# A small vision tower on one core: head norms one step later in the layer stage, and rank-major first maps with one-hot row tiles in the last stage

## The chip, the core and the metric

The kernel runs on one core of a Trainium2 chip. A core has five engines that run in parallel and meet at semaphores: TensorE (PE; matrix products and their weight loads, PEld), VectorE (DVE), ScalarE (ACT), GpSimd (POOL) and SyncE (SP, which issues the DMAs). Each engine works through its own list of instructions in order. The metric is the device time of one execution in microseconds, lower is better.

## The reference

64 images of 64 patches go through a patch projection, an attention block, a quantised feed-forward block, and then through the two parts that the change touches:

```python
# layer stage, twice: global heads, then local heads, on the output of a layer norm
q, k = rope(q, BASE), rope(k, BASE)
q, k = qk_norm(q), qk_norm(k)      # x * rsqrt(mean(x * x) + eps) per head of 16
probs = softmax(where(mask, q k^T / sqrt(HD), -1e30)); x = x + merge_heads(probs v) @ wo

# last stage, per row of a layer norm's output
d2 = x2 + p2[None, :] - 2.0 * (xf @ prototypes.T)          # 32 prototypes
w = softmax(-sqrt(max(d2, 0)) / t); topw, topi = top_k(w, 2); topw /= sum(topw)
for tslot in range(2):                                      # rank 16, 256 in, 256 out
    h = einsum('nri,ni->nr', B[idx], xf)
    y = einsum('nor,nr->no', A[idx], h) + bias[idx]
    out = out + wt * y
```

## The kernel before

The 4096 rows lie in 32 tiles of 128 rows (two images each), all of them in the chip's memory from start to end. The stages run one after the other. Inside a stage each engine has a function `step(t, ...)` that names, in a fixed order, the operations that it does in step t and for which tile: `scale_heads(t - 3)` works on the tile that entered three steps ago. `over` (L54) writes the first eight steps of a pass out one by one, loops over the rest four at a time, and then writes `DEPTH` more steps for the drain. So every engine's order is written by hand, a pipeline over tiles, and semaphores hold an operation until its inputs are there and its buffers are free. Most buffers are double: `s` and `1 - s` name the halves.

The layer stage (`layer_phase`, L639) sends 64 tiles through: 32 of the global pass, then 32 of the local one. A tile goes through layer norm (`front` on DVE and POOL, `normalise` on DVE), transpose and copy (`transpose_x`, `keep_xT`), projection into q, k and v (`project`), rotation (`rope`, whose product is L1002), squares of the rotated values (`square` on ACT, L863), their sums per head (`sum_squares` on DVE, L1015), a first guess of the inverse roots by logarithm and exponential (`guess_norms` on ACT), a correction (`head_norms` on POOL), the scaling (`scale_heads` on DVE), transposes (`transpose_qk`, `keep_qkT`), scores, exponentials (`exponent`), the value product and the denominators (`mix`), the inversion (`invert`, `divide`), the output projection (`output`) and the residual (`residual`, L1044). `transpose_x` and `transpose_qk` share one bank of PSUM, `xq`, and so wait for each other's copies. On VectorE a step runs residual, normalise, front, scale_heads, rope, sum_squares, divide. On ScalarE guess_norms is the last of a step, behind square.

The last stage (`experts_phase`, L1492) sends 32 tiles through. `turn_x` and `keep_x` transpose the normalised rows, `compare` gives the dots with the prototypes (L1582), `first_maps` the products with all 32 first maps of rank 16 (L1588: 512 columns move past the transposed rows), `choose` and `weigh` on DVE pick the best two and write their shares into a row of 32 (`shares`, L1756 to L1761), and multiply the maps' outputs by them (`low`, L1764). `turn_low` transposes those 512 columns in four blocks (L1595) and the shares (L1597), ACT copies both, `second` multiplies by the second maps (L1603) and by the bias (L1604), `finish` (L1771) adds the rows, and SP writes the tile out. A matmul of 32-bit values runs as two passes, a transpose as one.

Of the kernel before, what the change touches and what calls it, by code (L numbers as in the profile page):

```python
# [11 lines left out]
ALU = mybir.AluOpType  # L12
# [41 lines left out]
def over(eng, step, counts, depth, peel, unroll=2):  # L54
# [6 lines left out]
    def single(t):  # L61
        step(t, t // 2, t % 2, lambda lag: lag <= t < total + lag, lambda lag: t - lag >= first)

    done = 0
    for kind, count in enumerate(counts):
        for t in range(done, done + peel):
            single(t)
        with eng.Fori((done + peel) // unroll, (done + count) // unroll) as turn:
            for u in range(unroll):
                step(unroll * turn + u, unroll // 2 * turn + u // 2, u % 2, lambda lag: True, lambda lag: kind == 1)  # L70
        done += count
# [568 lines left out]
def layer_phase(nc, keep, tables, ahead):  # L640
# [9 lines left out]
    DEPTH, PEEL = 7, 8  # L650
    K_STEP = P + HD
    with ExitStack() as ctx:
# [24 lines left out]
        v_rows = sb("v_rows", [P, 2, GROUPS * HD])  # L677
# [63 lines left out]
        def _(pe):  # L741
# [20 lines left out]
            def transpose_qk(n, s):  # L762
                wait_for(pe, scaled, SCALED * (n + 1))
                wait_for(pe, xt_ready, upto_last(n + 2, total))
# [40 lines left out]
            def step(t, i, s, has, late):  # L805
                if has(2):
                    transpose_x(t - 2, s)
                if has(4):
                    scores(t - 4, s)
                if has(2):  # L810
                    project(t - 2, s, late(2))
                if has(5):
                    mix(t - 5, 1 - s)
                if has(3):
                    transpose_qk(t - 3, 1 - s)
                if has(6):
                    output(t - 6, s, late(6))
# [4 lines left out]
        def _(act):  # L822
# [21 lines left out]
            def spread_v(n, s):  # L844
                wait_for(act, rope_steps, ROPE * (n + 1))
                wait_for(act, pv_done, n - 1)
                for img in range(2):
                    for par in range(2):
                        nc.scalar.copy(  # L849
                            v_diag[par * SEQ:(par + 1) * SEQ, s, img, :, par * HD:(par + 1) * HD],  # L850
                            v_rows[img * SEQ:(img + 1) * SEQ, s, par * 32:par * 32 + 32].rearrange("p (j d) -> p j d", j=2),
# [22 lines left out]
            def step(t, i, s, has, late):  # L874
                if has(2):
                    keep_xT(t - 2, s)
                if has(4):
                    spread_v(t - 4, s)
                if has(4):
                    exponent(t - 4, s)  # L880
                if has(5):
                    invert(t - 5, 1 - s)
                if has(3):
                    keep_qkT(t - 3, 1 - s)
# [5 lines left out]
            over(act, step, counts, DEPTH, PEEL, 4)  # L890
# [65 lines left out]
        def _(dve):  # L956
# [42 lines left out]
            def rope(n, s, late):  # L999
# [10 lines left out]
                wait_for(dve, v_ready, SPREAD_V * (n - 1))  # L1010
                nc.vector.tensor_copy(v_rows[:, s], pj[:, QK:QKV]).then_inc(rope_steps, 1)
# [37 lines left out]
            def step(t, i, s, has, late):  # L1049
                if has(7):  # L1050
                    residual(t - 7, 1 - s, late(7))
# [4 lines left out]
                if has(3):  # L1056
# [4 lines left out]
                if has(5):  # L1061
                    divide(t - 5, 1 - s)

            over(dve, step, counts, DEPTH, PEEL, 4)


# [414 lines left out]
def experts_tables(nc, ctx, dram):  # L1481

    shapes = {"protos": [P, KC, PROTOS], "b_maps": [P, KC, LOW], "a_maps": [P, LOW // P, D], "number": [P, PROTOS],
              "temp": [P, 4], "bias": [P, D]}
    t = {what: ctx.enter_context(nc.sbuf_tensor(f"experts_{what}", shape, F32)) for what, shape in shapes.items()}
    pairs = [(t[what], dram[what]) for what in ("protos", "b_maps", "a_maps", "number")]
# [5 lines left out]
def experts_phase(nc, dram, out_dram, keep, tables):  # L1492
# [3 lines left out]
    with ExitStack() as ctx:  # L1496
# [10 lines left out]
        protos, b_maps, a_maps, bias, number, temp = (tables[k] for k in ("protos", "b_maps", "a_maps", "bias", "number", "temp"))  # L1507
# [8 lines left out]
        rstd = sb("rstd", [P, 2, 1])  # L1516
        xn = sb("xn", [P, 2, D])
        squares = sb("squares", [P, D])
        x_norm = sb("x_norm", [P, 2, 1])
        xT = sb("xT", [P, 2, KC, TILE])  # L1520
# [7 lines left out]
        picked = sb("picked", [P, 2, PROTOS])  # L1528
        shares = sb("shares", [P, 2, P])
        low = sb("low", [P, 2, LOW])  # L1530
# [397 lines left out]
```

## Time and profile before

| | us |
|---|---|
| median of 3 runs | 1312.83 (1311.15 to 1313.06) |
| the profiled execution | 1312.22 |
| its span, first to last instruction | 1310.4 |
| layer stage, about | 720 to 1123 |
| last stage, about | 1123 to 1310 |

The profile's page gives for the whole span PE 1112.2 us busy (85%), DVE 1002.2 (76%), ACT 676.7 (52%) and POOL 324.3 (25%). These are means over stages with different limits. The timeline lists instructions in order of time, with equal neighbours merged into one line (x16: sixteen passes), and in brackets how long the engine stood idle before the line and what released it. Waits of one kind are summed in a view of their own. A matmul's duration has a modelled end; the distance between starts is what it costs in a row of them.

### The profile page before, as it was taken

The numbers are of one execution on the slowest core, as the hardware profiler recorded it, in microseconds if no ns is written. First come the engines' busy times: TensorE is split into PE (matmuls) and PEld (weight loads), VectorE is DVE, ScalarE is ACT, GpSimd is POOL, SyncE is SP. The second block draws the span as 40 slices with busy tenths as digits, with TensorE's granted clock in tenths as the row PEclk, the third lists the DMA queues.
The fourth block names the chain that finished last, engine by engine and source line by source line (L and its number), as shares of the span: only waits on it lengthen the run. The fifth ranks groups of instructions, "written<-read, shape, count | busy, mean of one in ns | idle before, by whom it ended". The sixth has DMA issues, their size and how long they took to land. (4 is left out here: it accounts for less than half of the span.)

```text
span 1310.4 us, 27919 instructions
## 1 busy us (share of the span) xinstructions
PE 1112.2 (85%) x7532; PEld 748.0 (57%) x7532; DVE 1002.2 (76%) x3155; ACT 676.7 (52%) x1685; POOL 324.3 (25%) x960
## 2 busy tenths in 40 slices
PE   5999999998699999500996788889988888699998
PEld 4788888886544443100885455555555555477776
DVE  3899999998344499989333688888888888677775
ACT  1343444434333488787332477777777777233332
POOL 0124343432000000000000343434444443223331
PEclk9999999998799999855998899999999999899999
DMA  5111111110000033374101000000000000000000
GB/s 192 38 49 37 48 36 37 47 36 1 1 1 0 16 129 121 120 239 151 56 0 35 1 2 0 0 0 1 2 2 0 0 0 1 1 25 24 24 24 33
DMA packets 23573, 50.01 MB, mean 38 GB/s; under 512 B 3520, under 2 KB 8544, under 8 KB 23520
## 3 DMA queue, kind: packets, MB, share of 16 engines
q1 hardware_dynamic: 23520, 49.38, 11.2%
q8 instruction: 24, 0.39, 0.1%
q14 instruction: 29, 0.24, 0.1%
HBM read 32.59 MB, written 16.78 MB: 38 GB/s over the span
## 5 line engine op out<-in xcount | busy, mean ns | idle before, releaser
L1439 PE MATMUL down_out<-ffn_down,down_whole 128*128 128x256 f32 x384 | 86.4, 388 | 79.8 <-ACT down_whole L1428 79.8
L759 PE MATMUL layer_pj<-ffn_gate,layer_xT 128*128 128x384 f32 x256 | 102.0, 522 | 36.8 <-ACT layer_xT L829 36.8
L1439 PEld LDWEIGHTS down_out<-ffn_down,down_whole 128*128 128x128 f32 x384 | 73.9, 194 | 92.7 <-ACT down_whole L1428 80.7
L322 PE MATMUL patch_hy<-patch_w_patch,patch_patches 128*128 128x256 f32 x384 | 100.7, 417 | 8.6 <-DMA identity<-in_identity 7.9
L1219 PE MATMUL up_prod<-x_all,ffn_up 128*128 (+1 forms) x192 | 89.6, 607 | 5.3 <-PEq L1074 1.7
L322 PEld LDWEIGHTS patch_hy<-patch_w_patch,patch_patches 128*128 128x128 f32 x384 | 76.8, 206 | 25.0 <-DMA identity<-in_identity 7.9
L451 ACT ACTIVATE patch_probs<-patch_probs 128x512 f32<-128x512 f32 x64 | 40.3, 630 | 95.0 <-DVE patch_probs L577 95.0
L1143 PE MATMUL gate_prod<-x_all,ffn_gate 128*128 (+1 forms) x192 | 84.3, 596 | 0.0
L759 PEld LDWEIGHTS layer_pj<-ffn_gate,layer_xT 128*128 128x128 f32 x256 | 44.3, 193 | 66.9 <-issue 39.1
L1112 DVE TENSOR_REDUCE gate_peaks<-gate (+1 forms) x48 | 32.9, 686 | 56.0 <-ACT gate L1166 56.0
L835 ACT ACTIVATE layer_probs<-layer_sc 128x512 f32<-128x512 f32 x128 | 69.5, 595 | 2.0 <-PE layer_sc L781 0.5
L1219 PEld LDWEIGHTS up_prod<-x_all,ffn_up 128*128 128x128 f32 x192 | 34.2, 189 | 60.6 <-issue 38.6
L1588 PE MATMUL experts_first<-experts_b_maps,experts_xT 128*128 128x512 f32 x128 | 64.2, 625 | 1.2 <-DVE experts_low L1764 1.2
L361 PEld LDWEIGHTS patch_ao<-patch_v_diag,patch_probsT 128*128 128x128 f32 x512 | 62.7, 193 | 2.5 <-ACT patch_probsT L446 0.6
L426 ACT COPY patch_v_diag<-patch_v_rows 64x32 f32<-64x32 f32 x128 | 27.8, 218 | 69.0 <-PE patch_ao L361 62.2
L1603 PE MATMUL experts_yb<-experts_a_maps,experts_lowT 128*128 128x256 f32 x256 | 60.8, 380 | 2.2 <-ACT experts_sharesT L1636 2.2
L1428 ACT ACTIVATE down_whole<-down_magic 128x768 f32<-128x768 f32 x32 | 26.9, 842 | 66.7 <-DVE down_magic L1460 66.7
L1143 PEld LDWEIGHTS gate_prod<-x_all,ffn_gate 128*128 128x128 f32 x192 | 36.3, 192 | 43.0 <-issue 43.0
L361 PE MATMUL patch_ao<-patch_v_diag,patch_probsT 128*128 128x34 f32 x512 | 60.5, 274 | 0.3 <-ACT patch_probsT L446 0.3
L1603 PEld LDWEIGHTS experts_yb<-experts_a_maps,experts_lowT 128*128 128x128 f32 x256 | 48.4, 190 | 21.7 <-issue 13.9
L849 ACT COPY layer_v_diag<-layer_v_rows 64x32 f32<-64x32 f32 x256 | 55.2, 216 | 4.6
L1465 DVE SCALAR_TENSOR_TENSOR h_all<-down_out,scales,h_all 128x256 f32 (+1 forms) x32 | 15.5, 484 | 54.3 <-PE down_out L1439 54.3
(240 smaller groups left out, 2901.6 us busy)
## 6 DMA issues: line engine op xcount, KB each, us to landing
patch_patches<-in_patches SPq DMA_DIRECT2D x32, 384.0 KB, 3.0
up_rows_dram<-up_up_rows SPq DMA_DIRECT2D x48, 256.0 KB, 2.0
x_all<-up_rows_dram SPq DMA_DIRECT2D x24, 512.0 KB, 4.5
out<-experts_result SPq DMA_DIRECT2D x32, 128.0 KB, 1.7
patch_w_patch<-in_w_patch SPq DMA_DIRECT2D x1, 768.0 KB, 4.7
patch_ffn_raw<-in_ffn_gate SPq DMA_DIRECT2D x1, 768.0 KB, 7.1
patch_ffn_raw<-in_ffn_up SPq DMA_DIRECT2D x1, 768.0 KB, 8.5
patch_ffn_raw<-in_ffn_down SPq DMA_DIRECT2D x1, 768.0 KB, 9.8
```

The costliest lines, as they stand in the source:

```text
L322: mm = pe.matmul(hy[:, 0:D], patches[:, s, c], w_patch[:, c], start=c == 0, stop=c == PC - 1)
L361: mm = pe.matmul(ao[:, at:at + 2 * (HD + 1)], probsT[:, s, t, img * P:(img + 1) * P], v_diag[:, s, img, t % 2].rearrange("p g d -> p (g d) ...
L451: nc.scalar.activation(part, part, ACT.Exp, scale=scale).then_inc(exp_done, 1)
L759: mm = pe.matmul(pj[:, 0:QKV], xT[:, s, c], w_qkv[late][:, c], start=c == 0, stop=c == KC - 1)
L835: nc.scalar.activation(probs[:, s, 2 * rl:2 * rl + 2], sc[:, 2 * rl:2 * rl + 2, 0:2 * P], ACT.Exp, scale=scale).then_inc(exp_done, 1)
L849: nc.scalar.copy(v_diag[par * SEQ:(par + 1) * SEQ, s, img, :, par * HD:(par + 1) * HD], v_rows[img * SEQ:(img + 1) * SEQ, s, par * 32:par ...
L1112: nc.vector.tensor_reduce(keep["gate_peaks"][:, oc, bass.ds(g, 1)], gate[:, oc, bass.ds(g * GROUP, GROUP)], AX.X, ALU.max, apply_absolute_ ...
L1143: mm = pe.matmul(prod[:, oc], w_gate[:, c, oc * P:(oc + 1) * P], x_all[:, bass.ds(g * TPG, TPG), c * P:(c + 1) * P], start=c == 0, stop=c ...
L1219: mm = pe.matmul(prod[:, oc], w_up[:, c, oc * P:(oc + 1) * P], x_all[:, bass.ds(g * TPG, TPG), c * P:(c + 1) * P], start=c == 0, stop=c == ...
L1439: mm = pe.matmul(out[:, s, 0:D], whole[:, s, c], w_down[:, c], start=c == 0, stop=c == FC - 1)
L1588: mm = pe.matmul(first[:, s], xT[:, s, c], b_maps[:, c], start=c == 0, stop=c == KC - 1)
L1603: pe.matmul(yb[:, s, 0:D], lowT[:, s, c * P:(c + 1) * P], a_maps[:, c], start=c == 0, stop=False)
```

## The change

In the layer stage the sum of squares moves from behind `rope` to the head of VectorE's next step, and `guess_norms` from the end of ScalarE's step to behind `keep_xT` of the next. `scale_heads`, `transpose_qk`, `keep_qkT`, `spread_v`, `scores`, `exponent`, `mix`, `invert`, `divide`, `output` and `residual` all work on a tile that entered one step earlier than before, and `DEPTH` becomes 8. `v_rows` becomes a ring of four (`ring`, `r`), and the waits' counts follow. GpSimd's order stays.

In the last stage `first_maps` is turned round: blocks of the maps are now the loaded weights and the transposed rows move, so that its result comes out with ranks on the partitions (rank-major) and needs no transpose. The shares are written four times side by side and transposed in one go; `widen` multiplies 32-row slices of them with a constant table of ones and zeros (`expand`, a new input, loaded with the other tables), which gives every rank row its share; `weigh_maps` on DVE multiplies the two. `turn_low` goes. The bias product comes first and uses 32 rows. The normalisation moves from DVE to ACT, for which GpSimd prepares scale and shift in two more operations. `first_maps` moves from one step behind a tile's entry to five, `DEPTH` becomes 8, `xT` a ring of four. The three memsets of `bias` and `shares` go. ScalarE's step runs keep_x(t-2), keep_shares(t-5), normalise(t-1), keep_first(t-5), sum_squares(t-1), exponent(t-3); VectorE's runs finish(t-7), weigh(t-4) mixed with the statistics of t, gap(t-3), choose(t-2), weigh_maps(t-5).

```diff
-def over(eng, step, counts, depth, peel, unroll=2):
+def over(eng, step, counts, depth, peel, unroll=2, ring=2):
...
-    DEPTH, PEEL = 7, 8
+    DEPTH, PEEL = 8, 8
...
-                wait_for(pe, qkt_ready, n - 1)
+                wait_for(pe, qkt_ready, n - 2)
...
             def step(t, i, s, has, late):
                 if has(2):
                     transpose_x(t - 2, s)
-                if has(4):
-                    scores(t - 4, s)
+                if has(5):
+                    scores(t - 5, 1 - s)
                 if has(2):
                     project(t - 2, s, late(2))
-                if has(5):
-                    mix(t - 5, 1 - s)
-                if has(3):
-                    transpose_qk(t - 3, 1 - s)
                 if has(6):
-                    output(t - 6, s, late(6))
+                    mix(t - 6, s)
+                if has(4):
+                    transpose_qk(t - 4, s)
+                if has(7):
+                    output(t - 7, 1 - s, late(7))
...
                 if has(2):
                     keep_xT(t - 2, s)
+                if has(3):
+                    guess_norms(t - 3, 1 - s)
+                if has(5):
+                    spread_v(t - 5, 1 - s, (r + 3) % 4)
+                if has(5):
+                    exponent(t - 5, 1 - s)
+                if has(6):
+                    invert(t - 6, s)
                 if has(4):
...
+                    keep_qkT(t - 4, s)
                 if has(2):
                     square(t - 2, s)
-                if has(2):
-                    guess_norms(t - 2, s)
...
             def step(t, i, s, has, late):
-                if has(7):
-                    residual(t - 7, 1 - s, late(7))
+                r = s
+                s = r % 2
+                if has(3):
+                    sum_squares(t - 3, 1 - s)
+                if has(8):
+                    residual(t - 8, s, late(8))
                 if has(1):
                     normalise(t - 1, 1 - s, late(1))
                 if has(0):
                     front(t, s, late(0))
-                if has(3):
-                    scale_heads(t - 3, 1 - s)
+                if has(4):
+                    scale_heads(t - 4, s)
                 if has(2):
-                    rope(t - 2, s, late(2))
-                    sum_squares(t - 2, s)
-                if has(5):
-                    divide(t - 5, 1 - s)
...
+                    rope(t - 2, s, (r + 2) % 4, late(2))
+                if has(6):
+                    divide(t - 6, s)
...
-        first = bank("first", [P, 2, 512])
-        lt = bank("lt", [P, 512])
-        st = bank("st", [P, 512])
-        yb = bank("yb", [P, 2, 512])
+        first = bank("first", [P, 512])
+        wide = bank("wide", [P, 4, 512])
+        yb = bank("yb", [P, 512])
...
+            def turn_shares(n, s):
+                wait_for(pe, share_steps, SHARE * (n + 1))
+                wait_for(pe, xt_ready, upto_last(n + 3, TILES))
+                wait_for(pe, st_ready, n)
+                pe.transpose(xb[:, D:D + P], shares[:, s], identity[:, :]).then_inc(st_done, 1)
+
+            def first_maps(n, r):
+                wait_for(pe, first_ready, n)
+                for b in range(LOW // P):
+                    cols = slice(b * P, (b + 1) * P)
+                    for c in range(KC):
+                        mm = pe.matmul(first[:, cols], b_maps[:, c, cols], xT[:, r, c], start=c == 0, stop=c == KC - 1)
                 mm.then_inc(first_done, 1)
...
+            def widen(n, s):
+
+                wait_for(pe, st_ready, n + 1)
+                wait_for(pe, low_ready, n)
+                for b in range(LOW // P):
+                    rows, cols = slice((1 + b % 3) * PROTOS, (2 + b % 3) * PROTOS), slice(b // 3 * P, (b // 3 + 1) * P)
+                    mm = pe.matmul(wide[:, b, 0:P], expand[rows, cols], sharesT[rows, s], start=True, stop=True)
+                mm.then_inc(wide_done, 1)
+
+            def add_bias(n, s):
+                wait_for(pe, result_ready, n)
+                pe.matmul(yb[:, 0:D], sharesT[0:PROTOS, s], bias[0:PROTOS, :], start=True, stop=False)
+
+            def second(n, s):
+                wait_for(pe, low_ready, n + 1)
                 for c in range(LOW // P):
...
+                    mm = pe.matmul(yb[:, 0:D], lowT[:, s, c * P:(c + 1) * P], a_maps[:, c], start=False, stop=c == LOW // P - 1)
+                mm.then_inc(y_done, 1)
...
+                if has(2):
+                    turn_x(t - 2, s)
+                if has(5):
+                    turn_shares(t - 5, 1 - s)
+                if has(5):
+                    first_maps(t - 5, (r + 3) % 4)
+                if has(2):
+                    compare(t - 2, (r + 2) % 4)
+                if has(6):
+                    add_bias(t - 6, s)
+                if has(5):
+                    widen(t - 5, 1 - s)
+                if has(6):
+                    second(t - 6, s)
...
+                nc.scalar.activation(xn[:, s], h_all[:, n], ACT.Identity, bias=shift[:, s, 1:2], scale=rstd[:, s]).then_inc(xn_ready, 1)
...
+            def weigh_maps(n, s):
+                wait_for(dve, wide_done, n + 1)
+                wait_for(dve, first_ready, n + 1)
+                wait_for(dve, y_done, n - 1)
+                nc.vector.tensor_tensor(lowT[:, s].rearrange("p (b t) -> p b t", t=P), firstT[:, s].rearrange("p (b t) -> p b t", t=P),
+                                        wide[:, :, 0:P], ALU.mult).then_inc(low_ready, 1)
```

## Rows read from the trace of the kernel before

**Rows 1.** Waits of VectorE, 760-900 and 950-1100 us: total us, times, longest

```profile
DVE layer_sumsq L1015 <- ACT layer_squares L863: 10.6, 23, 0.5
...
DVE layer_sumsq L1015 <- ACT layer_squares L863: 9.6, 24, 0.4
```

**Rows 2.** Timeline of VectorE, rotated product: start us, us, engine line op out<-in

```profile
833.87 0.82 DVE L1002 TENSOR_TENSOR layer_turned<-layer_pj,ffn_up 128x640 f32<-128x640 f32 x1
...
882.23 0.82 DVE L1002 TENSOR_TENSOR layer_turned<-layer_pj,ffn_up 128x640 f32<-128x640 f32 x1
...
1026.61 0.82 DVE L1002 TENSOR_TENSOR layer_turned<-layer_pj,ffn_up 128x640 f32<-128x640 f32 x1
...
1075.88 0.82 DVE L1002 TENSOR_TENSOR layer_turned<-layer_pj,ffn_up 128x640 f32<-128x640 f32 x1
```

**Rows 3.** Timeline of all engines between the passes, one turn of the ring

```profile
922.38 0.64 PE L793 MATMUL layer_ao<-layer_probs,layer_v_diag 128*32 128x128 f32 x16
...
923.52 0.38 ACT L839 ACTIVATE layer_log_den<-layer_ao 128x256 f32<-128x256 f32 x1 [0.74 <-PE layer_ao L795]
...
924.26 0.57 ACT L857 COPY layer_qkT<-layer_xq 128x512 f32<-128x512 f32 x1
...
924.97 0.41 PE L752 MATMUL layer_xq<-identity,layer_xn 128*128 128x128 f32 x2
...
925.64 0.73 PE L781 MATMUL layer_sc<-layer_qkT 32*128 32x128 f32 x16
...
926.63 1.56 PE L759 MATMUL layer_pj<-ffn_gate,layer_xT 128*128 128x384 f32 x4 [0.26 <-ACT layer_xT L829]
...
928.11 0.64 PE L793 MATMUL layer_ao<-layer_probs,layer_v_diag 128*32 128x128 f32 x16
```

**Rows 4.** Last stage: busy time by stretch with granted clock, and one TensorE step

```profile
core 0: us, PE busy (x) PEld busy (x) DVE busy (x) ACT busy (x) POOL busy (x), PEclk, DMA share, GB/s
...
1120.00:1130.00 10.00, 3.35 (x13) 2.43 (x13) 5.50 (x26) 0.88 (x3) 1.48 (x4) 0.64 0.00 0
...
1160.00:1200.00 40.00, 39.84 (x187) 28.88 (x186) 31.61 (x175) 13.09 (x44) 13.21 (x32) 1.00 0.08 27
...
1162.58 0.60 PE L1595 MATMUL experts_lt<-identity,experts_low 128*128 128x128 f32 x4
...
1163.02 0.27 PE L1597 MATMUL experts_st<-identity,experts_shares 128*128 128x128 f32 x1
...
1163.37 0.63 PE L1582 MATMUL experts_dots<-experts_protos,experts_xT 128*128 128x32 f32 x4
...
1163.83 1.96 PE L1588 MATMUL experts_first<-experts_b_maps,experts_xT 128*128 128x512 f32 x4
...
1165.63 1.89 PE L1603 MATMUL experts_yb<-experts_a_maps,experts_lowT 128*128 128x256 f32 x8
```

**Rows 5.** Timeline of the last stage: its start, first tiles and last result

```profile
1124.13 0.27 DVE L1684 MEMSET experts_shares<- 128x256 f32 x1
...
1126.93 0.19 POOL L1658 TENSOR_TENSOR experts_small<-experts_mean_var,consts 128x1 f32<-128x1 f32 x1 [16.59 <-DVE experts_mean_var L1706]
...
1130.34 3.34 PE L1588 MATMUL experts_first<-experts_b_maps,experts_xT 128*128 128x512 f32 x4
...
1135.11 0.19 DVE L1731 SCALAR_TENSOR_TENSOR experts_near<-experts_dots,experts_sums 128x32 f32<-128x32 f32 x1 [1.89 <-PE experts_dots L1582]
...
1137.91 0.19 DVE L1761 TENSOR_TENSOR experts_shares<-experts_shares,experts_picked 128x32 f32<-128x32 f32 x1
...
1307.68 0.42 DVE L1771 TENSOR_TENSOR experts_result<-h_all,experts_yb 128x256 f32<-128x256 f32 x1 [3.29 <-PE experts_yb L1604]
```

**Rows 6.** Timeline of the drain of the layer stage, residual of two late tiles

```profile
1116.82 0.41 DVE L1044 TENSOR_TENSOR x_all<-x_all,layer_hy 128x256 f32<-128x256 f32 x1
...
1120.31 0.41 DVE L1044 TENSOR_TENSOR x_all<-x_all,layer_hy 128x256 f32<-128x256 f32 x1
```

More of the change, by code:

```diff
@@ L51, in carrier @@
     nc.vector.memset(spare, 0.0)
-def over(eng, step, counts, depth, peel, unroll=2):
+def over(eng, step, counts, depth, peel, unroll=2, ring=2):
     total, first = sum(counts), counts[0]
     def single(t):
-        step(t, t // 2, t % 2, lambda lag: lag <= t < total + lag, lambda lag: t - lag >= first)
+        step(t, t // 2, t % ring, lambda lag: lag <= t < total + lag, lambda lag: t - lag >= first)
     done = 0
@@ L69, in over @@
             for u in range(unroll):
-                step(unroll * turn + u, unroll // 2 * turn + u // 2, u % 2, lambda lag: True, lambda lag: kind == 1)
+                step(unroll * turn + u, unroll // 2 * turn + u // 2, u % ring, lambda lag: True, lambda lag: kind == 1)
         done += count
@@ L1581, in compare @@
                 for c in range(KC):
-                    mm = pe.matmul(dots[:, 0:PROTOS], xT[:, s, c], protos[:, c], start=c == 0, stop=c == KC - 1)
+                    mm = pe.matmul(dots[:, 0:PROTOS], xT[:, r, c], protos[:, c], start=c == 0, stop=c == KC - 1)
                 mm.then_inc(dots_done, 1)
-            def first_maps(n, s):
-                wait_for(pe, share_steps, SHARE * (n - 1))
-                for c in range(KC):
-                    mm = pe.matmul(first[:, s], xT[:, s, c], b_maps[:, c], start=c == 0, stop=c == KC - 1)
-                mm.then_inc(first_done, 1)
@@ L1644, in step @@
             def step(t, i, s, has, late):
-                if has(1):
-                    keep_x(t - 1, 1 - s)
-                if has(4):
-                    keep_low(t - 4, s)
-                if has(2):
-                    exponent(t - 2, s)
-            over(act, step, (TILES,), DEPTH, PEEL, 4)
+                r = s
+                s = r % 2
+                if has(2):
+                    keep_x(t - 2, (r + 2) % 4)
+                if has(5):
+                    keep_shares(t - 5, 1 - s)
+                if has(1):
+                    normalise(t - 1, 1 - s)
+                if has(5):
+                    keep_first(t - 5, 1 - s)
+                if has(1):
+                    sum_squares(t - 1, 1 - s)
+                if has(3):
+                    exponent(t - 3, 1 - s)
+            over(act, step, (TILES,), DEPTH, PEEL, 4, 4)
         @block.gpsimd
@@ L1746, in weigh @@
                     wait_for(dve, share_steps, SHARE * n + k)
-                one, two, all_of = share[:, s, 0:1], share[:, s, 3:4], shares[:, s, 0:PROTOS]
+                one, two = share[:, s, 0:1], share[:, s, 3:4]
                 if k == 0:
@@ L1909, in layouts @@
     out["bias"] = a["L1_ffn_bias"]
+    block, row, col = (v.astype(np.int64) for v in np.meshgrid(np.arange(4), np.arange(PROTOS), np.arange(P), indexing="ij"))
+    spread = np.zeros((4, PROTOS, 2, P), np.float32)
+    spread[1 + block % 3, row, block // 3, col] = row == block * (P // RANK) + col // RANK
+    out["expand"] = spread.reshape(P, 2 * P)
     out["number"] = np.broadcast_to(np.arange(PROTOS, dtype=np.float32), (P, PROTOS))
```

189 lines of the change are left out of this document (86 added, 103 removed).

## Prediction

> **What bounds the kernel now.** I read the stretches by stage first, then each touched stage's waits, then single steps in order of time. Only the layer stage (64 tile steps, about 720 to 1123 us) and the last stage (32 tiles, 1123 to 1310) are touched; all that lies before them stays.
>
> *Layer stage.* VectorE runs a fixed list of operations per step, one after the other. Its one regular wait is the reduction at L1015, for ScalarE's squares: 10.6 us over 23 steps in the first pass (0.46 a step) and 9.6 over 24 in the second (0.40) [rows 1]. The rotated product L1002 starts once a step, so its starts give the period: (882.23 - 833.87)/8 = 6.05 us in the first pass, (1075.88 - 1026.61)/8 = 6.16 in the second [rows 2]. The rest of these periods is VectorE at work, so VectorE with that hole sets the step.
>
> A second ring stands close behind. Between the passes VectorE has less to do, and a step takes 5.73 (922.38 to 928.11) [rows 3]. There the ring of TensorE and ScalarE turns: values times probabilities, logarithm, copy of the transposed heads, next transposes, scores, projection. In it the projection waits another 0.26 for ScalarE's xT copy, because that copy stands behind the guessed norms, which stand behind L1015.
>
> *Last stage.* TensorE is busy 39.84 of 40 us [rows 4]: here its queue is the bound, and VectorE's 31.61 is not. From the first tile's first maps (1130.34) to the last result (1307.68) are 177.3 us [rows 5].
>
> **The change, layer stage.** Each head-norm step moves a step back: the sum becomes VectorE's first operation of the next step, the guessed norms follow ScalarE's xT copy there, and scaled heads, transposes, scores, mix, output and residual follow. No operation or DMA is added.
>
> (a) VectorE. Between the rotation and the sum now stands the divide, which covers the squares. The hole goes: 6.05 - 0.46 = 5.59, and 6.16 - 0.40 = 5.76.
>
> (b) What is late next: the ring without its wait for xT. From [rows 3]: mix to logarithm 1.14, to the copy of qkT 0.74, to the next transposes 0.71, to the scores 0.67, the scores' busy time 0.73 in place of the interval that held the wait, projection to mix 1.48; 5.47 together. It lies below both VectorE periods, so VectorE sets them, and it becomes the period of the 8 steps between the passes.
>
> (c) Sum: 24 steps x 0.46 = 11.0, 24 x 0.40 = 9.6, 8 x (5.73 - 5.47) = 2.1: 22.7 us.
>
> (d) A depth of eight costs one more step in the drain. The late residuals stand 3.5 apart there (1116.82, 1120.31) [rows 6]; I count 3.5. The fill's steps become lighter but one more; I count nothing, bounds 3 either way.
>
> (e) The guessed norms now wait on ScalarE in front of the value copies, exponentials, inversion and qkT copy; VectorE's sum comes first in its step, so I price this at nothing as long as that cover holds. On GpSimd the norms still stand ahead of the tile's own rstd, which is wanted a step later. SP's queue gets one more table load in a stage where it is idle.
>
> 22.7 - 3.5 = 19.2; as two loops within 0.3 us of each other do not absorb every hiccup, I take **18**. Bounds 9 (the first pass stays at 5.73, the second gains half) and 24.
>
> **The change, last stage.** Since TensorE is the bound, I add up its queue per tile.
>
> - Three transposes (two of x, one of shares): four took 1162.58 to 1163.02, 0.11 each [rows 4]; 0.33. Four transposes of the weighted maps go.
> - First maps, now 16 passes with 128 columns, each with a weight load of its own, in place of 4 with 512. The trace has no such pass unpacked. Neighbours: 0.11 (transposes: a 128x128 load and 128 columns), 0.115 (dots: 1163.37 to 1163.83 for four, a full load each) [rows 4]. I take 0.112, nearest to both: 1.79 (1.76 to 1.84), as much as the 1.80 of before.
> - Dots 0.46 as before.
> - Bias: two passes of 256 columns, 1.73/8 = 0.216 each as in the second maps [rows 4]; 0.43. It uses 32 rows now, which saves nothing.
> - One-hot row tiles: 8 passes on 32 rows; two of the four blocks share the same rows, so four passes stand in sequence, 0.11 each plus a start: 0.50. The scores' 16 passes of this form took 0.73 [rows 3]. Bounds 0.30 (they start beside the bias) and 0.90 (all in sequence).
> - Changes between full rows and row tiles, in at the bias and out at the second maps. Nearest row: projection to the column-tiled mix takes 1.48 [rows 3], where four passes of 384 columns come to 1.30 at 0.216 per 256 columns; 0.18 is left. I take 0.15 each, 0.30 (0 to 0.36).
> - Second maps 1.73.
>
> Together 5.54 us a tile, bounds 5.01 and 6.05. "TensorEngine Tiling (Array Packing)" of the Trainium skill, section Tiling Modes, says that changing the mode drains TensorE; the 0.18 of rows 3 agrees with it, and without any drain the tile would take 5.24.
>
> VectorE loses the normalisation to ScalarE and keeps a product of 512 numbers a tile; by its 31.61 of 40 us it stays below 5.2 a tile, and TensorE sets the time. Its product for a tile waits for the row tiles; only the next step's residual stands behind it.
>
> Start: heavy matmuls now wait for the first tile's shares. Before, that row was complete at 1137.91 + 0.19 = 1138.1; three memsets of 0.27 go (0.8), the dots of tile 1 no longer wait behind first maps (1.89 at 1135.11), two GpSimd steps of 0.19 come (0.4) [rows 5]: 1135.8. TensorE's granted clock was 0.64 in 1120 to 1130, a mix of its two levels, after it had stood nearly idle (3.35 us busy of 10); the first tile's first maps took 3.34 there against 1.96 later [rows 4, 5]. I carry those 1.4 over. Three tiles' transposes and dots (0.68 each) are then already done.
>
> End: 1135.8 + 32 x 5.54 - 2.0 + 1.4 + 0.3 = 1312.8 against 1307.68: **+5** us, bounds -12 and +21.
>
> **Sum.** The profiled run took 1312.2 (span 1310.4), 0.6 below the median of the runs shown. 1312.2 - 18 + 5 = **1299**.
>
> **Rivals.**
> 1. *The last stage packs better* (row tiles beside the bias, no drain): 5.2 a tile, 11 us less, 1288. For it: passes on other rows run abreast in the scores. Against: the 0.18 at a change of form. 0.14.
> 2. *The row tiles run singly and each change costs its full 0.18*: 6.05 a tile, 16 more, 1315. Against: the scores' 16 passes in 0.73. 0.06.
> 3. *Loads of the short passes aren't hidden*: each of the 16 costs load plus stream, 0.11 more, so 1.76 x 32 = 56: 1355. The spacing of transposes speaks against it; it decides against the change from about 0.14 a pass on. "TensorE: Matmul & The Clock Gate" of the Trainium skill, Part 3 (The mechanism), has weight loads overlap matmuls in flight only on other row groups, which would give this; the transposes at 0.11 in rows 4 disagree. 0.03.
> 4. *The hole stays* (the slower end): ScalarE, now held by the guessed norms, delivers the squares late in spite of the divide, so the sum waits in its new place. The layer stage gains nothing and pays its extra step: 1312.2 + 3.5 + 5 = 1321. It decides once squares come over 0.4 late at the new place. Against: the squares follow the qkT copy (924.26, 0.57 long), and three more VectorE operations now stand before the sum. 0.05.
>
> **How the numbers follow.** My forecast has 0.72 with a spread of about 1291 to 1308 of its own; 0.04 of it lie within 0.2%. A difference of 0.2% (2.6 us) is about what a measurement of this kernel can tell from no change. Faster: 0.68 + 0.14 = 0.82. Same: 0.04 + half of rival 2, 0.07. Slower: 0.03 + 0.05 + the other half, 0.11. The range 1287 to 1312 takes in rival 1 and the forecast's spread and leaves out the rest.
>
> **What would show it.** Right: the wait at L1015's successor gone; layer steps near 5.6 and 5.8; a last-stage step near 5.5 with TensorE still full, its heavy work starting some 5 us later. Wrong: steps near 5.73 or above in the first pass (the ring holds), a wait of the sum for squares, first maps spaced over 0.12, or row tiles taking over 0.6.

## The result and the profile after

| | before | after |
|---|---|---|
| median, us | 1311.99 (1310.09 to 1313.06) | 1271.78 (1267.61 to 1272.54) |
| profiled execution, us | 1312.22 | 1271.99 |
| its span, us | 1310.4 | 1270.2 |

The ratio of the times is 0.9689, with a 95% interval of 0.9664 to 0.9713. The kernel is 40 us faster, not 13, and 1271.8 lies below the predicted range.

Where the 40 us lie is read from single instructions that start each stretch: the rotated product of tiles 0, 8, 32, 40 and 63, the last residual, and the last result. The timeline of VectorE gives the start in us in its first column. Before (its last result, 1307.68, stands in [rows 5]):

```profile
725.86 0.82 DVE L1002 TENSOR_TENSOR layer_turned<-layer_pj,ffn_up 128x640 f32<-128x640 f32 x1 [1.00 <-PE layer_pj L759]
...
773.22 0.82 DVE L1002 TENSOR_TENSOR layer_turned<-layer_pj,ffn_up 128x640 f32<-128x640 f32 x1
...
1105.25 0.82 DVE L1002 TENSOR_TENSOR layer_turned<-layer_pj,ffn_up 128x640 f32<-128x640 f32 x1
...
1122.00 0.42 DVE L1044 TENSOR_TENSOR x_all<-x_all,layer_hy 128x256 f32<-128x256 f32 x1 [0.82 <-PE layer_hy L802]
```

After:

```profile
727.95 0.82 DVE L1004 TENSOR_TENSOR layer_turned<-layer_pj,ffn_up 128x640 f32<-128x640 f32 x1 [1.00 <-PE layer_pj L759]
...
766.86 0.81 DVE L1004 TENSOR_TENSOR layer_turned<-layer_pj,ffn_up 128x640 f32<-128x640 f32 x1
...
1071.31 0.82 DVE L1004 TENSOR_TENSOR layer_turned<-layer_pj,ffn_up 128x640 f32<-128x640 f32 x1
...
1091.91 0.42 DVE L1046 TENSOR_TENSOR x_all<-x_all,layer_hy 128x256 f32<-128x256 f32 x1 [0.82 <-PE layer_hy L802]
...
1267.46 0.42 DVE L1823 TENSOR_TENSOR experts_result<-h_all,experts_yb 128x256 f32<-128x256 f32 x1 [2.71 <-PE experts_yb L1625]
```

Tiles 32 and 40 start between these, at 917.16 and 964.67 before and at 897.92 and 942.16 after.

| stretch | before | after | measured | predicted |
|---|---|---|---|---|
| layer stage, first 8 steps (fill) | 47.4 | 38.9 | -8.4 | 0 |
| rest of the first pass, 24 steps | 143.9 | 131.1 | -12.9 | -11.0 |
| between the passes, 8 steps | 47.5 | 44.2 | -3.3 | -2.1 |
| second pass, 23 steps | 140.6 | 129.2 | -11.4 | -9.6 |
| drain, to the last residual | 16.8 | 20.6 | +3.8 | +3.5 |
| last stage, from there to the last result | 185.7 | 175.6 | -10.1 | +5 |

(The prediction put its layer terms together at 19.2 and took 18.) What lies ahead of these stretches came 2.1 us later in this execution (727.95 against 725.86); with the -42.3 of the table that makes the span's -40.2.

**VectorE's hole.** The waits of VectorE (total us, times, longest) of 760 to 900 and 950 to 1050 us, beside [rows 1], no longer name the squares; the first line heads the list of 760 to 900, and the same wait, with 0.5 in all, that of 950 to 1050. The sum L1017 is in neither list, and nothing else of size came in its place. ScalarE now waits for that sum (second line, 760 to 900):

```profile
DVE layer_mean_var L989 <- DVE layer_stats L985: 0.6, 4, 0.2
...
ACT layer_logs L870 <- DVE layer_sumsq L1017: 17.1, 25, 0.9
```

**The ring behind it.** One turn between the passes, to be laid beside [rows 3]: from mix to mix 5.40 in place of 5.73, and the projection has lost its wait for xT. The mean of the eight steps there is longer than either turn, 5.53 after (44.2/8) and 5.94 before (47.5/8).

```profile
903.21 0.65 PE L793 MATMUL layer_ao<-layer_probs,layer_v_diag 128*32 128x128 f32 x16
...
907.13 1.56 PE L759 MATMUL layer_pj<-ffn_gate,layer_xT 128*128 128x384 f32 x4
...
908.61 0.64 PE L793 MATMUL layer_ao<-layer_probs,layer_v_diag 128*32 128x128 f32 x16
```

**The last stage.** The windows view (busy us and number of instructions of each engine, granted clock of TensorE; columns as in [rows 4]) and one TensorE step, to be laid beside [rows 4]:

```profile
1120.00:1160.00 40.00, 40.00 (x327) 36.66 (x326) 30.39 (x176) 17.72 (x56) 15.81 (x48) 1.00 0.08 27
...
1190.15 0.38 PE L1585 MATMUL experts_xb<-identity,experts_xn 128*128 128x128 f32 x2
...
1190.48 1.95 PE L1606 MATMUL experts_first<-experts_xT,experts_b_maps 128*128 128x128 f32 x16
1192.27 0.53 PE L1592 MATMUL experts_dots<-experts_protos,experts_xT 128*128 128x32 f32 x4
1192.73 0.48 PE L1620 MATMUL experts_yb<-experts_bias,experts_sharesT 32*128 32x256 f32 x1
1192.74 0.50 PE L1615 MATMUL experts_wide<-experts_sharesT,experts_expand 32*128 32x128 f32 x6
1193.05 0.37 PE L1620 MATMUL experts_yb<-experts_bias,experts_sharesT 32*128 32x256 f32 x1
1193.06 0.38 PE L1615 MATMUL experts_wide<-experts_sharesT,experts_expand 32*128 32x128 f32 x2
1193.37 1.99 PE L1625 MATMUL experts_yb<-experts_a_maps,experts_lowT 128*128 128x256 f32 x8
```

TensorE is full, as before. A step takes 5.05 (1190.15 to the next tile's transposes at 1195.20). The first maps take 1.79 (1190.48 to 1192.27). The row tiles L1615 start 0.01 after the first pass of the bias L1620 and end with its second one: two different instructions run abreast, and from bias to second maps it is 0.64. Over the middle of the stage (results of tiles 8 to 24) the period is 5.05, against 5.36 before.

### The profile page after: what moved, and what is told of

It is laid out like the page before. It is cut to its first block and busy times, and to the rows that moved or that the text cites. A ratio compares the mean times of both kernels' runs of the same rounds, so it can differ in the third digit from the quotient of the medians.

```text
span 1270.2 us, 29086 instructions
## 1 busy us (share of the span) xinstructions
PE 1101.2 (87%) x8044; PEld 775.1 (61%) x8044; DVE 988.9 (78%) x3120; ACT 690.8 (54%) x1717; POOL 329.7 (26%) x1024
## 5 line engine op out<-in xcount | busy, mean ns | idle before, releaser
L1625 PE MATMUL experts_yb<-experts_a_maps,experts_lowT 128*128 128x256 f32 x256 | 63.8, 392 | 0.0
L1606 PE MATMUL experts_first<-experts_xT,experts_b_maps 128*128 128x128 f32 x512 | 63.4, 278 | 0.0
L1606 PEld LDWEIGHTS experts_first<-experts_xT,experts_b_maps 128*128 128x128 f32 x512 | 60.9, 195 | 0.2
L937 POOL TENSOR_TENSOR layer_sumsq<-layer_sumsq,layer_half_eps 128x20 f32<-128x20 f32 x64 | 18.4, 288 | 160.7 <-ACT layer_guess L872 160.7
```

What stands on the lines that cost most here:

```text
L1606: mm = pe.matmul(first[:, cols], b_maps[:, c, cols], xT[:, r, c], start=c == 0, stop=c == KC - 1)
L1625: mm = pe.matmul(yb[:, 0:D], lowT[:, s, c * P:(c + 1) * P], a_maps[:, c], start=False, stop=c == LOW // P - 1)
```

## The experiments

Each run was timed beside the kernel before, on the same chip; the ratio with its 95% interval is to that kernel. The changed kernel stands at 0.9689. Lengths of steps are means between starts of the rotated product, 24 steps from tile 8 to tile 32 for the first pass and 23 from tile 40 to tile 63 for the late one; in the changed kernel they are 5.46 and 5.62.

### One stage at a time

`e1_layer_only` takes the changed layer stage and the old last stage:

```diff
 layer_phase:   as after (DEPTH = 8)
-experts_phase: as after
+experts_phase: as before
```

> The changed layer stage with the last stage as it was. Theory (the layer stage gave more than the prediction's 18 us, because its fill became shorter too): 28 to 32 us less than the kernel before, about 1282. Rival (the layer stage gave the 18 of the prediction and the rest came from the last stage): about 1294.

Measured: 1281.25 us, 0.9757 (0.9738 to 0.9777), 30.8 us less. `e2_last_only` is the other half:

```diff
-layer_phase:   as after
+layer_phase:   as before (DEPTH = 7)
 experts_phase: as after
```

> The changed last stage with the layer stage as it was. Theory (a tile of the last stage takes 5.05 us): 8 to 12 us less than the kernel before, about 1302. Rival (it costs the 5 us of the prediction and the layer stage brought all): about 1317.

Measured: 1302.76 us, 0.9933 (0.9917 to 0.995), 9.3 us less. The halves add up to 40.1 and the whole change gave 40.2, so within the runs' spread nothing passes between the stages. Both of the prediction's terms were off: 31 for 18, and -9 for +5.

### The last stage: which of its prices was wrong

`e3_bias_full` keeps the row tiles from running beside the bias by giving the bias all 128 rows (zeros in the table's other rows, two memsets more, not shown):

```diff
-pe.matmul(yb[:, 0:D], sharesT[0:PROTOS, s], bias[0:PROTOS, :], start=True, stop=False)
+pe.matmul(yb[:, 0:D], sharesT[:, s], bias[:, :], start=True, stop=False)
```

> The changed kernel with the bias product over all 128 rows again (rows of zeros in the table, as before), so that the row tiles cannot run beside it. Theory (bias and row tiles run abreast because they stand on different rows, which hides about 0.4 us a tile): 10 to 15 us more than the changed kernel, bias to second maps 1.0 to 1.1 us in place of 0.64. Rival (they follow one another anyway, and the prediction's single prices were too high): within 2 us, bias to second maps 0.64 still.

Measured: 1288.92 us, 0.9822 (0.9805 to 0.9838): 17 us more than the changed kernel. One step of TensorE:

```profile
1194.23 0.68 PE L1620 MATMUL experts_yb<-experts_bias,experts_sharesT 128*128 128x256 f32 x2
1194.84 0.71 PE L1615 MATMUL experts_wide<-experts_sharesT,experts_expand 32*128 32x128 f32 x8
1195.48 1.99 PE L1625 MATMUL experts_yb<-experts_a_maps,experts_lowT 128*128 128x256 f32 x8
```

Bias and row tiles follow one another now: 0.61 (1194.23 to 1194.84) and 0.64 (to 1195.48), 1.25 in place of 0.64. A step takes 5.56 (the first maps start at 1192.08 and 1197.64). That agrees with the prediction's 5.54, which had added them one behind the other.

`e4_one_group` leaves the bias on its 32 rows but puts all four blocks of row tiles on the next 32 (the table of ones is laid out to match, not shown):

```diff
-rows, cols = slice((1 + b % 3) * PROTOS, (2 + b % 3) * PROTOS), slice(b // 3 * P, (b // 3 + 1) * P)
+rows, cols = slice(PROTOS, 2 * PROTOS), slice(b * P, (b + 1) * P)
```

> The changed kernel with all four row-tile products on the same 32 rows, so that their eight passes stand in sequence. Theory (passes on one group of rows queue at 0.11 us each, on different groups they run abreast): bias to second maps 0.9 to 1.0 us in place of 0.64, 8 to 12 us more than the changed kernel. Rival (the groups do not matter): within 2 us.

Measured: 1287.39 us, 0.9807 (0.9791 to 0.9823), 15.6 us more than the changed kernel, above the 8 to 12 expected.

```profile
1194.65 0.48 PE L1620 MATMUL experts_yb<-experts_bias,experts_sharesT 32*128 32x256 f32 x1
1194.65 0.48 PE L1615 MATMUL experts_wide<-experts_sharesT,experts_expand 32*128 32x128 f32 x2
1194.97 0.37 PE L1620 MATMUL experts_yb<-experts_bias,experts_sharesT 32*128 32x256 f32 x1
1194.98 0.83 PE L1615 MATMUL experts_wide<-experts_sharesT,experts_expand 32*128 32x128 f32 x6
1195.74 1.99 PE L1625 MATMUL experts_yb<-experts_a_maps,experts_lowT 128*128 128x256 f32 x8
```

Two row-tile passes still run beside the first bias pass, where the changed kernel has six. The six others start beside the second one and queue on their one group of rows past its end, and the second maps start 1.09 after the bias, not 0.64: 0.45 a tile, 14 us in 32. What lets passes run abreast is that they stand on different rows.

`e5_bias_apart` puts the bias between the first maps and the dots:

```diff
                     first_maps(t - 5, (r + 3) % 4)
+                if has(6):
+                    add_bias(t - 6, s)
                 if has(2):
                     compare(t - 2, (r + 2) % 4)
-                if has(6):
-                    add_bias(t - 6, s)
```

> The changed kernel with the bias product moved between the first maps and the dots, so that it no longer stands beside the row tiles, and two more changes between full rows and row tiles occur in a tile. Theory (abreast hides 0.4, a change of form costs 0 to 0.1 of it): 0.4 to 0.6 us a tile, 12 to 19 us more. By the prediction's 0.15 a change: 0.7 a tile, 22 us. Rival (neither costs): within 2 us.

Measured: 1294.13 us, 0.9869 (0.9847 to 0.989), 22 us more than the changed kernel: the figure that goes with the prediction's 0.15.

```profile
1193.71 1.95 PE L1606 MATMUL experts_first<-experts_xT,experts_b_maps 128*128 128x128 f32 x16
1195.59 0.69 PE L1620 MATMUL experts_yb<-experts_bias,experts_sharesT 32*128 32x256 f32 x2
1196.21 0.63 PE L1592 MATMUL experts_dots<-experts_protos,experts_xT 128*128 128x32 f32 x4
1196.77 0.71 PE L1615 MATMUL experts_wide<-experts_sharesT,experts_expand 32*128 32x128 f32 x8
1197.41 1.99 PE L1625 MATMUL experts_yb<-experts_a_maps,experts_lowT 128*128 128x256 f32 x8
```

The first maps now take 1.88 to the bias (1193.71 to 1195.59) and not 1.79; bias 0.62, dots 0.56, row tiles 0.64. A step takes 5.86 (first maps at 1193.71 and 1199.57), 0.30 more than in the run with the full bias. Both runs have bias and row tiles one behind the other; this one has four changes between full rows and row tiles where that one has two. So a change costs about 0.15, as predicted. It is a mean over the two: the bias's rows and the order differ too, and the dots alone go from 0.36 (1193.87 to 1194.23 in the run with the full bias) to 0.56.

### The layer stage: VectorE's hole or a ring

`e6_guess_last` puts half of the move back: the guessed norms at the end of ScalarE's step, the sum at the head of VectorE's next step.

```diff
                 if has(2):
                     keep_xT(t - 2, s)
-                if has(3):
-                    guess_norms(t - 3, 1 - s)
...
                     square(t - 2, s)
+                if has(2):
+                    guess_norms(t - 2, s)
```

> The changed kernel, but the guessed norms stand at the end of ScalarE's step again (for the tile of two steps back), while VectorE's sum stays at the head of its next step. Theory (a ring sum, guess, xT copy, projection, rotation, divide, sum then closes every step: 0.59 + 0.57 + 0.88 + 1.65 + 2.81 = 6.5 us from rows of the changed kernel, in place of 5.5 to 5.7): 45 to 60 us more than the changed kernel, slower than the kernel before. Rival (only VectorE's hole at the sum mattered, and the order on ScalarE does not): within 5 us of the changed kernel.

Measured: 1334.66 us, 1.017 (1.0153 to 1.0187): 63 us more than the changed kernel, and slower than the kernel before. The steps of the first pass take 6.51, against 5.46 in the changed kernel; 6.5 is what the ring was expected to add up to. Over the whole run I had expected less, 45 to 60. Waits of 800 to 900 us:

```profile
ACT layer_logs L870 <- DVE layer_sumsq L1017: 16.2, 15, 1.2
...
PE layer_pj L759 <- ACT layer_xT L829: 15.0, 15, 1.4
...
DVE layer_turned L1004 <- PE layer_pj L759: 7.0, 15, 0.6
```

The sum waits for nothing here either, and yet the step is a microsecond longer: ScalarE waits for the sum (over 1 us a step), the projection for ScalarE's xT (1 us a step), and VectorE's rotation for the projection (7.0 in 15 steps). So taking VectorE's hole away gains nothing by itself: with the guess left at the end of ScalarE's step, a ring over ScalarE's order sets every step. That is this run's ring and not that of the passes before, where the rotation waits for nothing [rows 2] and VectorE's one regular wait is that for the squares [rows 1]. The fill, the first eight steps, takes 49.8 here, 47.4 before and 38.9 after.

`e7_no_second` leaves out the second residual of the late pass, 0.41 us of VectorE a tile, so that the last stage works on other numbers (the count that signals the first residual's end follows, not shown):

```diff
-                if late:
-                    wait_for(dve, out_steps, OUT * n + 1)
-                    nc.vector.tensor_tensor(h_all[:, tile], h_all[:, tile], x_all[:, tile], ALU.add).then_inc(out_steps, 1)
```

> The changed kernel without the second residual of the late pass (h_all += x_all is left out, 0.41 us of VectorE a tile), so that the last stage gets other numbers. Theory (VectorE sets the late steps at 5.68, the ring of TensorE and ScalarE stands at 5.4 to 5.47 right behind it): 5 to 8 us less than the changed kernel, late steps 5.4 to 5.5. Rival 1 (VectorE alone, nothing behind it): 12 us less, late steps 5.25. Rival 2 (VectorE does not set the step): no change.

Measured: 1265.83 us, 0.9644 (0.9628 to 0.966), 6 us less than the changed kernel; the late steps go from 5.62 to 5.42, not to 5.20. VectorE set them, and something at 5.42 stands right behind. The windows of 960 to 1060 us name it; the first line is the changed kernel, the second this one, the third the whole list of TensorE's waits in it (total us, times, longest):

```profile
960.00:1060.00 100.00, 94.91 (x1018) 56.34 (x1016) 93.33 (x319) 76.94 (x230) 45.89 (x156) 1.00 0.00 0
```

```profile
960.00:1060.00 100.00, 98.40 (x1074) 58.84 (x1076) 91.54 (x314) 80.69 (x242) 45.30 (x166) 1.00 0.00 0
...
PE layer_xq L752 <- ACT layer_qkT L857: 0.6, 4, 0.2
```

TensorE goes from 94.91 to 98.40 busy of 100 us and waits for 0.6. By these views the floor of 5.42 is TensorE's own list; no run shortens that list to test it.

### Can the rest of VectorE's work go elsewhere?

`e8_second_on_pool` moves that residual to GpSimd, as the last operation of its step:

```diff
...
+            def second_residual(n, late):
+                if late:
+                    tile = tile_of(n, late)
+                    wait_for(pool, out_steps, OUT * (n + 1))
+                    nc.gpsimd.tensor_tensor(h_all[:, tile], h_all[:, tile], x_all[:, tile], ALU.add)
...
```

> The changed kernel with the second residual of the late pass moved from VectorE to GpSimd, at the end of its step. Theory (VectorE sets the late steps, the ring stands at 5.4 to 5.47): 4 to 8 us less than the changed kernel. Rival (GpSimd then delivers the norms late, or the two engines slow each other): no change or up to 10 us more.

Measured: 1271.75 us, 0.9681 (0.9665 to 0.9697): no change, the rival. Groups of 960 to 1060 us (times, busy us, mean ns): the same VectorE product in the changed kernel and here, and one place where it meets GpSimd's addition.

```profile
L1037 DVE SCALAR_TENSOR_TENSOR layer_minus_inv<-layer_close,layer_near_inv 128x256 f32<-128x256 f32 x18 | 7.7, 425 | 0.6
```

```profile
L1045 DVE SCALAR_TENSOR_TENSOR layer_minus_inv<-layer_close,layer_near_inv 128x256 f32<-128x256 f32 x18 | 13.8, 764 | 0.6
...
1023.00 0.73 POOL L951 TENSOR_TENSOR h_all<-h_all,x_all  x1
...
1023.21 0.80 DVE L1045 SCALAR_TENSOR_TENSOR layer_minus_inv<-layer_close,layer_near_inv 128x256 f32<-128x256 f32 x1
```

The product grows from 425 to 764 ns while the addition of 0.73 runs beside it. VectorE is rid of 0.41 and pays 0.34 of it back; the late steps come to 5.53, and the 2 us that this leaves over the pass are within the spread of the runs (1269.70 to 1272.78).

`e11_guess_later` moves the guessed norms one place further back on ScalarE, behind the exponentials:

```diff
-                if has(3):
-                    guess_norms(t - 3, 1 - s)
                 if has(5):
                     spread_v(t - 5, 1 - s, (r + 3) % 4)
                 if has(5):
                     exponent(t - 5, 1 - s)
+                if has(3):
+                    guess_norms(t - 3, 1 - s)
```

> The changed kernel with the guessed norms one place later still on ScalarE, behind the exponentials, so that ScalarE no longer stands waiting for VectorE's sum (0.6 to 0.8 us a step). Theory (VectorE, full, sets the steps at 5.47 and 5.61 and everything behind it has room): within 3 us of the changed kernel. Rival (ScalarE's wait is part of what sets the step): 10 us less or more.

Measured: 1272.6 us, 0.9685 (0.9651 to 0.9718): no change, with steps of 5.48 and 5.61. ScalarE's wait for the sum, 16.7 us of 960 to 1060 in the changed kernel, is gone here, and nothing is gained: it costs nothing as long as VectorE sets the step.

`e9_late_norm_act` adds to this the late pass's normalisation on ScalarE:

```diff
+                    nc.scalar.activation(xn[:, s], x_all[:, tile_of(n, late)], ACT.Copy, scale=rstd[:, s, 1:2]).then_inc(xn_ready, 2)
...
-                    nc.vector.tensor_scalar(xn[:, s], x_all[:, tile], rstd[:, s, 1:2], None, ALU.mult).then_inc(xn_ready, 2)
...
```

> As the run with the guessed norms behind the exponentials, and the late pass's normalisation (0.35 us on VectorE) moved to ScalarE behind its copy of xT. Theory (the ring that showed at 5.42 us a step holds ScalarE's wait for the sum, which is gone here, so that VectorE alone sets the late steps): late steps 5.27, 7 to 10 us less than the changed kernel. Rival (that ring runs through TensorE alone): late steps 5.42, 4 to 6 us less.

Measured: 1293.29 us, 0.9835 (0.9796 to 0.9873). Neither: some 20 us more than the changed kernel, late steps of 6.27. `e10_norm_act` does it in both passes (ScalarE: Identity with scale and shift):

> The normalisation of both passes moved to ScalarE (GpSimd prepares the shift in two more operations), with the guessed norms behind the exponentials. VectorE loses 0.41 us a step in the first pass and 0.35 in the late one. Theory (VectorE sets both passes, ScalarE has the room): first steps 5.06 to 5.2, late steps 5.27, 15 to 20 us less than the changed kernel. Rival (a ring of 5.42 through TensorE stands behind): 5 to 8 us less.

Measured: 1329.17 us, 1.0115 (1.0073 to 1.0156), steps of 6.69 and 6.33. The timeline of the late-pass run shows what both expectations had left out:

```profile
999.61 0.22 ACT L878 ACTIVATE layer_guess<-layer_logs 128x20 f32<-128x20 f32 x1
...
999.99 0.23 POOL L945 TENSOR_TENSOR layer_sumsq<-layer_sumsq,layer_half_eps 128x20 f32<-128x20 f32 x1 [3.34 <-ACT layer_guess L878]
...
1003.01 0.51 ACT L835 ACTIVATE layer_xn<-x_all,layer_rstd 128x256 f32 x1 [1.02 <-POOL layer_rstd L937]
```

ScalarE's normalisation stands 1.02 for GpSimd's rstd, GpSimd makes it behind the head norms, these stand 3.34 for the guess, and the guess stands on ScalarE behind the normalisation of its step: again a ring, closed by an order on a third engine. `e12_front_first` opens it, on the run with both passes:

```diff
-                if has(3):
-                    head_norms(t - 3, 1 - s)
                 if has(0):
                     front(t, s, late(0))
+                if has(3):
+                    head_norms(t - 3, 1 - s)
```

> The run with both normalisations on ScalarE again, with one thing changed: on GpSimd the tile's own rstd now stands ahead of the head norms, so that ScalarE's normalisation no longer waits behind its own guess of the step before (that ring, guess, head norms, rstd, normalise, exponentials, guess, showed at 6.3 to 6.7 us a step). Theory (with that ring opened, VectorE sets both passes): first steps 5.06 to 5.2, late steps 5.27, 12 to 20 us less than the changed kernel. Rival (a ring of 5.42 through TensorE stands behind): 5 to 8 us less.

Measured: 1268.14 us, 0.9647 (0.9621 to 0.9673), steps of 5.43 and 5.42: the rival's floor. The order on GpSimd alone makes 61 us here (1329.17 to 1268.14). The windows of both passes:

```profile
790.00:890.00 100.00, 98.37 (x1072) 58.56 (x1072) 92.01 (x316) 90.45 (x259) 54.75 (x184) 1.00 0.00 0
960.00:1060.00 100.00, 98.28 (x1066) 58.74 (x1054) 93.85 (x314) 88.22 (x258) 49.09 (x170) 1.00 0.00 0
```

TensorE is busy 98 of 100 us in both passes, so by these rows taking more from VectorE would gain little. The median is 3.6 us below that of the changed kernel, less than the 5 to 8 of the rival, and the two intervals overlap (0.9673 and 0.9664), so I don't call it faster than that one.

## Why the prediction was wrong

*Layer stage, the steps (a) to (c): right in kind, a little small.* The hole went, no new wait came, and VectorE sets both passes: 5.46 and 5.62 for the predicted 5.59 and 5.76, the ring 5.40 for 5.47. The terms give 27.6 for 22.7. The periods from which I started were a little long: 6.05 came from eight steps of [rows 2], and the mean of 24 is 143.9/24 = 6.00, which less 0.46 is 5.54. That does not touch the terms. The terms were small for two reasons. A step of the first pass lost 0.08 more than the wait that I counted (12.9/24 against 0.46), one of the second 0.10 more (11.4/23 against 0.40); what makes this difference I did not settle. And the 0.26 of one turn between the passes was taken for all eight, which lost 0.41 each. The 1.2 taken off for hiccups was not lost either.

*Layer stage, step (d), the fill: the first wrong step.* I wrote that I count nothing, with bounds of 3 either way; it gave 8.4: 6.5 in its first four steps (23.3 to 16.8) and 0.5 a step in the other four, as in the passes. I had read the hole at [rows 1] as a wait for squares, priced where VectorE is full. But more hangs on the same sum: ScalarE's guess, behind it GpSimd's norms and VectorE's scaling, and ScalarE's xT copy and the projection; the next rotation follows both. In the first steps of the fill, where VectorE has fewer operations to do, that ring and not VectorE's work sets the step. The trace of before shows it at the peeled steps, here between the rotations at 737.86 and 743.19: the guess waits for the sum, the projection for the xT copy behind the guess, and VectorE's scaling for the norms; the rotation at 743.19 follows the scaling without a wait of its own.

```profile
740.44 0.31 ACT L870 ACTIVATE layer_logs<-layer_sumsq,layer_rms_eps_act 128x20 f32<-128x20 f32 x1 [0.55 <-DVE layer_sumsq L1015]
...
741.32 1.56 PE L759 MATMUL layer_pj<-ffn_gate,layer_xT 128*128 128x384 f32 x4 [0.89 <-ACT layer_xT L829]
...
742.58 0.43 DVE L1021 TENSOR_TENSOR layer_qz<-layer_qk,layer_qk_rms 128x256 f32<-128x256 f32 x1 [0.96 <-POOL layer_qk_rms L943]
```

The scaling's wait of 0.96 stands in the first three turns (730.47, 736.02, 742.58); in the changed kernel, where the norms have a step more, the scaling waits for GpSimd once in the fill, for 0.27. The run with the guess put back has 49.8 in the fill. No run changes the fill alone, so this account of it rests on that run and on the trace. Step (b) had named the wait for xT, 0.26 in [rows 3], but only for the steps between the passes.

A part of the 8.4 goes with TensorE's clock. `e4_one_group` has the changed kernel's layer stage and took 41.3 in the fill, its first two steps 5.19 and 5.20 in place of 3.83 and 4.19. In before the longest turn, 731.08 to 737.86, ends on a projection that took 2.43, against the 1.56 above. These are the windows before, after and in that run:

```profile
730.00:735.00 5.00, 4.05 (x25) 2.06 (x27) 3.73 (x14) 2.02 (x7) 1.89 (x7) 0.54 0.00 0
...
730.00:735.00 5.00, 2.75 (x9) 1.64 (x10) 4.34 (x16) 1.93 (x7) 2.36 (x9) 1.00 0.00 0
...
730.00:735.00 5.00, 3.15 (x7) 1.64 (x7) 3.59 (x14) 1.26 (x4) 2.04 (x8) 0.50 0.00 0
```

The granted clock was 0.54, 1.00 (2.4 GHz) and 0.50 (1.2 GHz), with TensorE busy 2.04, 3.34 and 3.16 us in the five us ahead. So up to 2.4 of the 8.4 can be the clock of this one execution; 6.1 are left against the run that had the slow clock too. The drain's extra step cost 3.8, 3.5 were counted.

*Last stage, the row tiles: the second wrong step.* The prediction lets eight row-tile passes follow the bias at 0.50 a tile; they cost nothing, since they stand on other rows than the bias and run beside it. 0.50 x 32 is 16 us, and the term came out 15.1 lower (-10.1 for +5). The other prices of that sum held to 0.1: made to run one behind the other, the tile takes 5.56 against the predicted 5.54, a change between full rows and row tiles costs about 0.15, the first maps 1.79; the second maps take 1.83 for 1.73, and the bias with its two changes 0.64 for 0.73. Rival 1 was this mechanism, with a chance of 0.14, priced at 5.2 with its changes free; in truth the changes stay and the row tiles go. The row against it that I named, 0.18 at a change of form, speaks of the changes only. The row for it, sixteen passes of the scores in 0.73 where a pass alone takes 0.11 [rows 3, 4], speaks of just this question, and I used it inside the row tiles and not between them and the bias. The Trainium skill's page "TensorE: Matmul & The Clock Gate", Part 3 (The mechanism), describes matmuls on different row groups as running concurrently, with starts some ns apart; the trace agrees (the row tiles start 0.01 after the bias).

*The start* was right within a microsecond: the shares of tile 0 were complete 13.2 us after the last residual (1091.91 to 1104.82 + 0.29), where the prediction has 13.8 (1122.00 to 1135.8). The first tile's first maps ran slowly, 2.96 against 1.95 later, in ten us whose granted clock was 0.62, a mix of 1.2 and 2.4 GHz, behind ten (1090 to 1100) in which it was 0.69 and TensorE busy for 3.88:

```profile
1100.00:1110.00 10.00, 8.40 (x49) 7.04 (x48) 7.97 (x63) 5.60 (x18) 6.15 (x18) 0.62 0.01 3
...
1104.82 0.29 DVE L1809 TENSOR_TENSOR experts_shares<-experts_one_share,experts_picked 128x128 f32<-128x128 f32 x1
...
1105.43 2.96 PE L1606 MATMUL experts_first<-experts_xT,experts_b_maps 128*128 128x128 f32 x16
```

*The rivals.* Loads of the short passes were hidden: sixteen passes took 1.79, 0.112 each. A point of the same section of the Trainium skill has weight loads overlap only with matmuls on other row groups; these passes, all on full rows, disagree. The hole did not stay. The sign of the whole was right, but each half was read too low, and the last stage with the wrong sign.

## What to carry to other kernels

A result for which the busiest engine waits a little can also hold other engines, in a ring over their orders: follow what hangs on the awaited result to where it comes back, add the links up, and price the ring in each stretch by itself, the fill included. On TensorE, ask of each pair of neighbouring instructions, not of each instruction, whether they stand on different rows; small products on other rows beside a longer one can cost nothing. Before moving an operation to an engine with room, write down what that engine's order then makes wait, since such a move closed a new ring here twice.

## What the runs showed of the hardware

- Two different matmul instructions, one pass of 32 rows by 256 columns and several of 32 rows by 128 on other rows, run abreast: 0.64 us for both with the change at their end, against 1.25 in sequence.
- A change between full rows and row tiles costs about 0.15 us, as a mean (5.86 against 5.56 for two changes more).
- GpSimd's addition of 128x256 values from two places in SBUF (0.73 us) stretched a VectorE product of the same size beside it from 0.43 to 0.76 on average. The Trainium skill's page "SBUF — State Buffer", section "SBUF: two separate sides", says that a VectorE operation with two inputs in SBUF and a GpSimd operation that reads SBUF exclude each other; the row at 1023.21, which overlaps the addition by 0.52, grew by 0.37 and ends after it, agrees in kind.
